# Flamingo block on one core: the self attention's score tiles from split queries and keys

## The chip, the cores and the metric

One core of a Trainium2 chip runs the whole program in one launch. The metric is device time in microseconds (us) of that core; lower is better. Three executions of the kernel before took 1384.33, 1386.4 and 1390.8 us, so the median is 1386.4 us.

## The reference, cut to what matters

The block takes x (8 batches x 512 tokens x 256) and a context, and computes a gated cross attention with 16 heads and then a gated block of self attention and a mixture of experts. The change lies in the self attention:

```python
nx = _rmsnorm(X, g1)                                  # X: (8, 512, 256) after the cross attention and a layer norm
Q = (nx @ Wq.T).reshape(B, S, H, dk).transpose(0, 2, 1, 3)   # H = 4 heads of dk = 64
Kc = nx @ Wkc.T                                       # one key head of 64 for all four query heads
Vc = nx @ Wvc.T                                       # one value head of 64
scores = jnp.einsum('bhsd,btd->bhst', Q, Kc) * scale  # scale = 64 ** -0.5
attn = jax.nn.softmax(scores, axis=-1)
out = jnp.einsum('bhst,btd->bhsd', attn, Vc)
out = out.transpose(0, 2, 1, 3).reshape(B, S, d) @ Wo.T
```

All arrays are float32.

## The kernel before, in words

Three functions run one after the other: `cross_attention` (0 to about 625 us of the span), `self_attention` (about 625 to 1010 us) and `experts` (the rest).

**Self attention.** The work of a batch is eight *units*. A unit is 128 queries of two heads: `u` runs over `hp` (the pair of heads, 0 or 1) and `t` (the block of 128 queries, 0 to 3). The two heads of a pair lie in the two halves of the 128 partitions of the query tile, 64 rows each, so the key has to lie in both halves too. `kv` holds keys in rows 0 to 63 and values in rows 64 to 127; `k_up` holds a second copy of the keys in rows 64 to 127 (lines 943 and 944, ScalarE, after the projection "K").

**Scores** (`scores`, line 1164, products at line 1174). For each unit TensorE makes two products, one for each half `a`: 64 rows of contraction, 128 queries, 512 keys, into one PSUM bank each (`ps_s[:, v % 2, a, :]`). Both operands are float32. The trace shows a float32 product of this kind as two MATMUL records (64 units x 2 = 128 records for each half), and a float32r product as one.

**Behind the scores.** VectorE takes the maximum of each tile (`maxima`, line 1034), ScalarE the exponential with its sum (`exponentials`, line 982), VectorE the reciprocal and the scaling (`norm_p`, 1041 and 1044), TensorE turns the scaled tiles (`turn`, 1146), ScalarE and VectorE copy one half each (989 and 1071), and TensorE multiplies with the values (`weigh_values`, 1160).

**The order.** Each engine runs its own list in the order written, eight steps `u` for each batch `b` (`all_bodies`: a first body for batch -1, one body for each batch, one after the last; most of them a loop). At step `u` TensorE does `turn` of unit `u`, `weigh_values` of unit `u-1` and `scores` of unit `u+3`; VectorE does `maxima` of unit `u+2`, the copy for unit `u` and `norm_p` of unit `u+1`; ScalarE copies for unit `u` and takes the exponentials of unit `u+2`.

Between these stand the *tasks* of the table `TASKS` (line 793), at places A, B and C of a step of TensorE:

```python
TASKS = {(0, "B"): ["V"], (1, "A"): ["X0"], (1, "B"): ["X1"], (2, "A"): ["W0"], (2, "B"): ["W1"],
         (3, "B"): ["Q0"], (4, "C"): ["K"], (5, "B"): ["Q1"], (6, "A"): ["Y0"],
         (6, "B"): ["Y1"], (7, "B"): ["L"]}
```

X turns the normalised input of the next batch, Q and K project queries and keys of the next batch (lines 1112 and 1107), V turns the values out of `kv` (1118), W is the output projection of the batch before (1124), Y and L its layout and logits for the experts (1130, 1136). All tasks share one PSUM bank, `ps_m`. `freed` (line 804) names the semaphore that the next task waits for before it may write the bank: after K it is `k_ready`, after Q it is `q_ready`, and ScalarE raises both when it has copied the bank out (lines 943, 944 and 947).

On VectorE the tasks' own work stands at the end of a step: `add_res` (1053) at steps 2 and 3, `normalize_moe` (1028) at step 5, `normalize` (1020) at step 6, `make_base` (1060) at step 7. On ScalarE the tasks' copies follow the exponentials of the step, and at step 4 the copy of the finished output, `copy_o` (976), stands behind the copies of K; `weigh_values` of step 5 writes the bank that `copy_o` reads, so it waits for that copy.

**Cross attention** already multiplies split operands: its queries and keys are stored as a float32r high word and a float32r low word (`q_hi`, `q_lo`, ..., lines 371 and 453), stacked along the contraction, and each score tile is one float32r product of 96 or 100 rows (lines 600 and 611).

Of the kernel before, what the change touches and what calls it, by code (L numbers as in the profile page):

```python
# [678 lines left out]
def self_attention(nc, x1, g_ffn, g1, wqT, wkvT, woT, g2, wrT, identity, key_rows, x_norm, base, x_moe,  # L679
# [6 lines left out]
    with ExitStack() as ctx:  # L686
        def sb(name, shape, dt=F32):
            return ctx.enter_context(nc.sbuf_tensor("sa_" + name, shape, dt))
# [4 lines left out]
        def sem(name):  # L693
            return ctx.enter_context(nc.semaphore("sa_" + name))
# [19 lines left out]
        xnT = sb("xnT", [P, DH, T])  # L714
        q_sb = sb("q", [P, DH, T])
        kv = sb("kv", [P, T])
        k_up = sb("k_up", [P, T])
        values = sb("values", [P, QT, KC])
# [36 lines left out]
        kv_done = sem("kv_done")  # L755
        k_ready = sem("k_ready")
        q_done = sem("q_done")
        q_ready = sem("q_ready")
        v_turned = sem("v_turned")
        v_ready = sem("v_ready")  # L760
# [38 lines left out]
        def tasks(b, u, place, lo, hi):  # L799
            for name in TASKS.get((u, place), []):  # L800
                if lo <= AHEAD[name[0]] <= hi:
                    yield name[0], int(name[1:] or 0), b + AHEAD[name[0]]

        def freed(kind, i, b):
            return {"X": (xT_copied, 2 * b + i + 1), "K": (k_ready, b + 1), "Q": (q_ready, 2 * b + i + 1),
                    "V": (v_ready, b + 1), "W": (x2_ready, 2 * b + i + 1),
                    "Y": (moe_ready, 2 * b + i + 1), "L": (logits_copied, b + 1)}[kind]
# [124 lines left out]
        def _(act):  # L932
# [3 lines left out]
            def task(kind, i, b):  # L936
# [4 lines left out]
                elif kind == "K":  # L941
                    act.wait_ge(kv_done, b + 1)
                    act.copy(kv[:, :], ps)
                    act.copy(k_up[KC:P, :], ps_m[0:KC, :]).then_inc(k_ready, 1)
                elif kind == "Q":
                    act.wait_ge(q_done, 2 * b + i + 1)
                    act.mul(q_sb[:, i, :], ps, KC ** -0.5).then_inc(q_ready, 1)
                elif kind == "V":
# [56 lines left out]
        def _(dve):  # L1005
# [17 lines left out]
            def normalize_moe(b):  # L1023
# [3 lines left out]
                for t in range(QT):  # L1027
                    dve.tensor_scalar(xn2[:, t, :], x2[:, t, :], rms2[:, 1, t:t + 1], None, ALU.mult).then_inc(xn2_ready, 1)

            def maxima(b, u):  # L1030
                g, v = unit(b, u, 2), (u + 2) % UNITS
                for a in range(2):
                    dve.wait_ge(s_ready, 2 * g + a + 1)
                    dve.tensor_reduce(neg_max[:, v % 4, a:a + 1], ps_s[:, v % 2, a, :], AX.X, ALU.max, negate=True)\  # L1034
                       .then_inc(max_done, 1)
# [29 lines left out]
            def body(b, lo, hi, prev):  # L1065
                for u in range(UNITS):
# [15 lines left out]
                    if u == 7 and lo < 0:  # L1082
                        make_base(b - 1)

            statistics(0)
# [5 lines left out]
        def _(pe):  # L1091
            pe.wait_ge(consts, 16 * 8)

            def task(kind, i, b, prev):
# [20 lines left out]
                elif kind == "V":  # L1115
                    pe.wait_ge(k_ready, b + 1)
                    for t in range(QT):
# [46 lines left out]
            def scores(b, u):  # L1164
                g, v, n = unit(b, u, 3), (u + 3) % UNITS, (u + 3) // UNITS
                hp, t = v // QT, v % QT
                if v == 0:
                    pe.wait_ge(k_ready, b + n + 1)
                if t == 0:
                    pe.wait_ge(q_ready, 2 * (b + n) + hp + 1)  # L1170
                past(pe, exp_done, 2 * g - 2)
                for a in range(2):
                    half = slice(KC * a, KC * a + KC)
                    pe.matmul(ps_s[:, v % 2, a, :], q_sb[half, hp, t * P:(t + 1) * P], (kv, k_up)[a][half, :],  # L1174
                              start=True, stop=True).then_inc(s_ready, 1)

# [795 lines left out]
```

## Time and profile before

| | |
|---|---|
| median of three executions | 1386.4 us |
| the profiled execution, its own time | 1384.47 us |
| its span (first to last instruction) | 1382.6 us |
| TensorE busy over the span | 1160.2 us (84%) |
| VectorE busy | 904.5 us (65%) |
| ScalarE busy | 673.4 us (49%) |
| GpSimd busy | 313.2 us (23%) |
| mean granted TensorE clock | 0.937 of full speed |
| self attention's score products | first 656.9 us, last 974.8 us |
| one batch of the self attention | about 39 us |

The profiled execution's own time is 1.9 us more than its span (the launch and the end lie around it) and 1.9 us less than the median. The profile names engines PE (TensorE matmuls), PEld (TensorE weight loads, which overlap matmuls), DVE (VectorE), ACT (ScalarE), POOL (GpSimd) and SP (SyncE). In a row of the timeline stand the start, the duration of the merged group in us, the engine, the line, the operation, what it writes and reads, how many instructions are merged, and in brackets the idle time of the engine before it with what ended it. The duration of a matmul record includes its way through the pipeline; what a product costs TensorE is read from one start to the next.

### The profile page before, as it was taken

The page shows a single profiled execution, that of the slowest core. Times are in us where ns is not written, and L with a number is a line of the kernel's source. Part 1 is how long each engine was busy: PE and PEld are TensorE (multiplying, and loading weights), DVE is VectorE, ACT ScalarE, POOL GpSimd, SP SyncE. Part 2 cuts the span into 40 slices and gives each one's busy share as a digit, 9 for nine tenths or more (in the row PEclk, how much of TensorE's full clock was granted, in tenths as well). Part 3 has the DMA queues.
Part 4 walks back from the last instruction along what each step waited for, and adds up shares of the span by engine and source line. Part 5 has one row for each costly group of instructions (what it writes and reads, how often), then busy time and mean ns, then how long its engine had stood idle before and what let it go on. Part 6 is the DMA issues. An engine that isn't in the chain of part 4 may idle for free. (4 is left out here: it accounts for less than half of the span.)

```text
span 1382.6 us, 23751 instructions
## 1 busy us (share of the span) xinstructions
PE 1160.2 (84%) x6564; PEld 727.2 (53%) x6565; DVE 904.5 (65%) x1999; ACT 673.4 (49%) x1465; POOL 313.2 (23%) x563
## 2 busy tenths in 40 slices
PE   4899999999999999984888998999736947999980
PEld 2344545454545454531456555566525736888860
DVE  4878777777777777701777766666566744666655
ACT  2266666666666666550555655555413423444430
POOL 1001010101001010003432123300007882444440
PEclk9699999999999999996999999999958988999995
DMA  4323232323232322102112321222388872333329
GB/s 118 68 41 77 60 77 66 75 68 72 61 85 62 84 62 62 40 31 82 47 61 93 108 70 67 91 77 78 110 242 299 263 218 81 102 98 100 98 79 362
DMA packets 111478, 139.38 MB, mean 101 GB/s; under 512 B 14529, under 2 KB 92097, under 8 KB 111425
## 3 DMA queue, kind: packets, MB, share of 16 engines
q1 hardware_dynamic: 102592, 116.50, 30.6%
q0 software_dynamic: 6528, 17.90, 3.3%
q10 hardware_dynamic: 2304, 4.33, 0.8%
q8 instruction: 27, 0.44, 0.1%
q14 instruction: 27, 0.21, 0.0%
HBM read 69.80 MB, written 45.30 MB: 83 GB/s over the span
## 5 line engine op out<-in xcount | busy, mean ns | idle before, releaser
L489 DVE TENSOR_REDUCE xa_row_max<-xa_ps_s 128x1 f32<-128x512 f32 x512 | 329.4, 686 | 140.1 <-PE xa_ps_s L600 138.9
L386 ACT ACTIVATE xa_probs<-xa_ps_t 128x512 f32<-128x512 f32 x512 | 285.2, 596 | 182.8 <-PE xa_ps_t L611 181.6
L600 PE MATMUL xa_ps_s<-xa_k_slab,xa_q_slab 96*128 96x512 f32 x512 | 247.5, 489 | 15.6 <-DVE xa_row_max L489 7.9
L611 PE MATMUL xa_ps_t<-xa_q_slab,xa_k_slab 100*128 100x512 f32 x512 | 210.4, 414 | 3.3 <-ACT xa_probs L386 3.3
L600 PEld LDWEIGHTS xa_ps_s<-xa_k_slab,xa_q_slab 96*128 96x128 f32 x512 | 99.8, 195 | 178.6 <-DVE xa_row_max L489 151.2
L1034 DVE TENSOR_REDUCE sa_neg_max<-sa_ps_s 128x1 f32<-128x512 f32 x128 | 82.4, 685 | 87.9 <-PE sa_ps_s L1174 87.9
L623 PE MATMUL xa_ps_o<-xa_probs,xa_v_aug 128*32 128x512 f32 x1024 | 136.4, 604 | 1.1 <-ACT xa_probs L386 0.9
L611 PEld LDWEIGHTS xa_ps_t<-xa_q_slab,xa_k_slab 100*128 100x128 f32 x512 | 97.0, 191 | 27.8 <-ACT xa_probs L386 15.3
L309 POOL TENSOR_TENSOR xa_tick<-xa_tick 128x1 f32<-128x1 f32 x40 | 7.7, 192 | 451.1 <-PE xa_ps_o L623 373.1
L982 ACT ACTIVATE sa_probs<-sa_ps_s,sa_neg_max 128x512 f32<-128x512 f32 x128 | 87.3, 692 | 3.0 <-DVE sa_neg_max L1034 3.0
L1146 PEld LDWEIGHTS sa_ps_p<-sa_ident,sa_probs 128*128 128x128 f32 x512 | 55.5, 141 | 49.7 <-issue 34.8
L1590 ACT ACTIVATE mo_s_act<-mo_ps_h 128x256 f32<-128x256 f32 x72 | 27.7, 384 | 107.0 <-PE mo_ps_h L1868 107.0
L888 POOL TENSOR_TENSOR sa_tick<-sa_tick 128x1 f32<-128x1 f32 x80 | 16.6, 212 | 272.2 <-DVE sa_mv L1014 153.2
L1503 POOL DMA_INDIRECT rows_x_scratch<-mo_x_rows,mo_slots x64 | 74.1, 1158 | 18.3 <-issue 17.1
L1160 PE MATMUL sa_ps_o<-sa_pT,sa_values 128*64 128x128 f32 x1024 | 70.0, 279 | 7.3 <-ACT sa_oT L976 7.3
L1503 POOL DMA_INDIRECT rows_y_scratch<-mo_stage,mo_dest_u x72 | 70.9, 985 | 16.7 <-POOL mo_tick L1500 9.8
L1174 PE MATMUL sa_ps_s<-sa_kv,sa_q 64*128 64x512 f32 x128 | 71.6, 640 | 1.4 <-ACT sa_probs L982 1.4
L1146 PE MATMUL sa_ps_p<-sa_ident,sa_probs 128*128 128x128 f32 x512 | 69.5, 279 | 3.8 <-DVE sa_probs L1044 3.6
L1174 PE MATMUL sa_ps_s<-sa_k_up,sa_q 64*128 64x512 f32 x128 | 71.6, 640 | 0.0
L1764 DVE TENSOR_TENSOR mo_h_full<-mo_s_act,mo_ps_h 128x256 f32<-128x256 f32 x72 | 30.4, 422 | 60.3 <-ACT mo_s_act L1590 60.3
L989 ACT COPY sa_pT<-sa_ps_p 128x512 f32<-128x512 f32 x64 | 37.5, 587 | 62.5 <-PE sa_ps_p L1146 61.8
L1160 PEld LDWEIGHTS sa_ps_o<-sa_pT,sa_values 128*64 128x64 f32 x1024 | 54.7, 136 | 19.4 <-issue 12.9
(204 smaller groups left out, 2260.4 us busy)
## 6 DMA issues: line engine op xcount, KB each, us to landing
mo_x_rows<-rows_x_scratch SPq DMA_DIRECT2D x72, 129.0 KB, 2.1
xa_k_slab<-xa_k_hi SPq DMA_DIRECT2D x128, 64.0 KB, 2.4
xa_q_slab<-xa_q_hi SPq DMA_DIRECT2D x64, 128.0 KB, 2.3
mo_x_rows<-x_tok_scratch SPq DMA_DIRECT2D x16, 512.0 KB, 6.2
mo_stage<-in_w13T SPq DMA_DIRECT2D x9, 512.0 KB, 5.4
xa_xt<-in_x SPq DMA_DIRECT2D x8, 512.0 KB, 3.4
xa_k_slab<-xa_k_lo SPq DMA_DIRECT2D x64, 64.0 KB, 2.3
xa_q_slab<-xa_q_lo SPq DMA_DIRECT2D x32, 128.0 KB, 2.4
```

The costliest lines, as they stand in the source:

```text
L386: act.activation(probs[:, i % 8, :], ps_t[:, i % T_BANKS, :], ACT.Exp, scale=DK ** -0.5).then_inc(exp_done, 1)
L489: dve.tensor_reduce(row_max[:, par, t, c:c + 1], ps_s[:, i % S_BANKS, :], AX.X, ALU.max).then_inc(max_done, 1)
L600: pe.matmul(ps_s[:, i % S_BANKS, :], q_slab[0:96, 2 * p + c // 2, t * P:(t + 1) * P], k_slab[0:96, HP * p + c, :], start=True, stop=True). ...
L611: pe.matmul(ps_t[:, i % T_BANKS, :], k_slab[0:100, HP * p + h, c * P:(c + 1) * P], q_slab[0:100, 2 * p + h // 2, :], start=True, stop=True ...
L623: mm = pe.matmul(ps_o[32 * j:32 * j + 32, :], v_aug[:, c, HP * p + j, :], probs[:, (HP * k + j) % 8, :], start=(c == 0), stop=(c == QT - 1 ...
L982: act.activation(probs[:, v % 4, a, :], ps_s[:, v % 2, a, :], ACT.Exp, bias=neg_max[:, v % 4, a:a + 1], scale=1.0, accum_out=r_sum[:, v % ...
L989: act.copy(pT[:, u % 2, 0, :, :].rearrange("p c q -> p (c q)"), ps_p[:, 0, :]).then_inc(p_copied[0], 1)
L1034: dve.tensor_reduce(neg_max[:, v % 4, a:a + 1], ps_s[:, v % 2, a, :], AX.X, ALU.max, negate=True)\
L1146: mm = pe.transpose(ps_p[:, a, c * P:(c + 1) * P], probs[:, u % 4, a, c * P:(c + 1) * P], ident[:, :])
L1160: mm = pe.matmul(ps_o[KC * a:KC * a + KC, t * P:(t + 1) * P], values[:, c, :], pT[:, v % 2, a, c, :], start=(c == 0), stop=(c == QT - 1), ...
L1174: pe.matmul(ps_s[:, v % 2, a, :], q_sb[half, hp, t * P:(t + 1) * P], (kv, k_up)[a][half, :], start=True, stop=True).then_inc(s_ready, 1)
L1503: pool.indirect_dma_start(dst, bass.IndirectOffsetOnAxis(ap=index, axis=0), src, None).then_inc(signal, 16)
```

## The change

Queries and keys are each kept as two float32r words: a high word, which is ScalarE's copy of the PSUM bank rounded to float32r, and a low word, which is the bank less the high word, from VectorE. A score tile is then the sum of three float32r products, accumulated in PSUM: high x high, high x low, low x high (low x low is left out). The three products of both halves alternate (`a` is the inner loop).

- ScalarE's task K makes three copies where it made two: the high keys into both halves (64 rows each), and `kv`. Its task Q writes `q_hi` in place of `q_sb`.
- VectorE gets a new function `low_words`. After K it waits for all three copies and makes two subtractions of 64 x 512; after each Q it makes one scaled subtraction of 128 x 512. It stands at the end of VectorE's steps 4 (K), 3 and 5 (Q).
- The bank `ps_m` is free after K and Q when the low word is made, no longer when the high word is; the scores wait for the low words.

```diff
@@ -712,9 +712,11 @@
         xf = sb("xf", [P, QT, D])
         xn = sb("xn", [P, QT, D])
         xnT = sb("xnT", [P, DH, T])
-        q_sb = sb("q", [P, DH, T])
+        q_hi = sb("q_hi", [P, DH, T], F32R)
+        q_lo = sb("q_lo", [P, DH, T], F32R)
         kv = sb("kv", [P, T])
-        k_up = sb("k_up", [P, T])
+        k_hi = sb("k_hi", [P, T], F32R)
+        k_lo = sb("k_lo", [P, T], F32R)
         values = sb("values", [P, QT, KC])
         neg_max = sb("neg_max", [P, 4, 2])
         probs = sb("probs", [P, 4, 2, T])
@@ -754,8 +756,10 @@
         xT_copied = sem("xT_copied")
         kv_done = sem("kv_done")
         k_ready = sem("k_ready")
+        k_lo_ready = sem("k_lo_ready")
         q_done = sem("q_done")
         q_ready = sem("q_ready")
+        q_lo_ready = sem("q_lo_ready")
         v_turned = sem("v_turned")
         v_ready = sem("v_ready")
         s_ready = sem("s_ready")
@@ -802,7 +806,7 @@
                     yield name[0], int(name[1:] or 0), b + AHEAD[name[0]]
 
         def freed(kind, i, b):
-            return {"X": (xT_copied, 2 * b + i + 1), "K": (k_ready, b + 1), "Q": (q_ready, 2 * b + i + 1),
+            return {"X": (xT_copied, 2 * b + i + 1), "K": (k_lo_ready, b + 1), "Q": (q_lo_ready, 2 * b + i + 1),
                     "V": (v_ready, b + 1), "W": (x2_ready, 2 * b + i + 1),
                     "Y": (moe_ready, 2 * b + i + 1), "L": (logits_copied, b + 1)}[kind]
 
@@ -940,11 +944,12 @@
                     act.mul(xnT[:, i, :], ps, g1_sb[:, i:i + 1]).then_inc(xT_copied, 1)
                 elif kind == "K":
                     act.wait_ge(kv_done, b + 1)
-                    act.copy(kv[:, :], ps)
-                    act.copy(k_up[KC:P, :], ps_m[0:KC, :]).then_inc(k_ready, 1)
+                    for a in range(2):
+                        act.copy(k_hi[KC * a:KC * a + KC, :], ps_m[0:KC, :]).then_inc(k_ready, 1)
+                    act.copy(kv[:, :], ps).then_inc(k_ready, 1)
                 elif kind == "Q":
                     act.wait_ge(q_done, 2 * b + i + 1)
-                    act.mul(q_sb[:, i, :], ps, KC ** -0.5).then_inc(q_ready, 1)
+                    act.mul(q_hi[:, i, :], ps, KC ** -0.5).then_inc(q_ready, 1)
                 elif kind == "V":
                     act.wait_ge(v_turned, b + 1)
                     act.copy(values[:, :, :], ps.rearrange("p (t d) -> p t d", d=2 * KC)[:, :, KC:]).then_inc(v_ready, 1)
@@ -1026,6 +1031,16 @@
                 past(dve, tok_stored, 16 * b)
                 for t in range(QT):
                     dve.tensor_scalar(xn2[:, t, :], x2[:, t, :], rms2[:, 1, t:t + 1], None, ALU.mult).then_inc(xn2_ready, 1)
+
+            def low_words(kind, i, b):
+                if kind == "K":
+                    dve.wait_ge(k_ready, 3 * b + 3)
+                    dve.tensor_tensor(k_lo[0:KC, :], ps_m[0:KC, :], k_hi[0:KC, :].bitcast(F32), ALU.subtract)
+                    dve.tensor_tensor(k_lo[KC:P, :], ps_m[0:KC, :], k_hi[0:KC, :].bitcast(F32), ALU.subtract).then_inc(k_lo_ready, 1)
+                else:
+                    dve.wait_ge(q_ready, 2 * b + i + 1)
+                    dve.scalar_tensor_tensor(out=q_lo[:, i, :], in0=ps_m[:, :], scalar=KC ** -0.5, in1=q_hi[:, i, :].bitcast(F32),
+                                             op0=ALU.mult, op1=ALU.subtract).then_inc(q_lo_ready, 1)
 
             def maxima(b, u):
                 g, v = unit(b, u, 2), (u + 2) % UNITS
@@ -1081,6 +1096,10 @@
                         normalize(b + 2)
                     if u == 7 and lo < 0:
                         make_base(b - 1)
+                    for place in "ABC":
+                        for kind, i, bb in tasks(b, u, place, lo, hi):
+                            if kind in "KQ":
+                                low_words(kind, i, bb)
 
             statistics(0)
             normalize(0)
@@ -1113,7 +1132,7 @@
                                        start=(h == 0), stop=(h == DH - 1))
                     mm.then_inc(q_done, 1)
                 elif kind == "V":
-                    pe.wait_ge(k_ready, b + 1)
+                    pe.wait_ge(k_ready, 3 * b + 3)
                     for t in range(QT):
                         mm = pe.transpose(ps[:, t * P:(t + 1) * P], kv[:, t * P:(t + 1) * P], ident[:, :])
                     mm.then_inc(v_turned, 1)
@@ -1165,14 +1184,17 @@
                 g, v, n = unit(b, u, 3), (u + 3) % UNITS, (u + 3) // UNITS
                 hp, t = v // QT, v % QT
                 if v == 0:
-                    pe.wait_ge(k_ready, b + n + 1)
+                    pe.wait_ge(k_lo_ready, b + n + 1)
                 if t == 0:
-                    pe.wait_ge(q_ready, 2 * (b + n) + hp + 1)
+                    pe.wait_ge(q_lo_ready, 2 * (b + n) + hp + 1)
                 past(pe, exp_done, 2 * g - 2)
-                for a in range(2):
-                    half = slice(KC * a, KC * a + KC)
-                    pe.matmul(ps_s[:, v % 2, a, :], q_sb[half, hp, t * P:(t + 1) * P], (kv, k_up)[a][half, :],
-                              start=True, stop=True).then_inc(s_ready, 1)
+                for n, (q, k) in enumerate(((q_hi, k_hi), (q_hi, k_lo), (q_lo, k_hi))):
+                    for a in range(2):
+                        half = slice(KC * a, KC * a + KC)
+                        mm = pe.matmul(ps_s[:, v % 2, a, :], q[half, hp, t * P:(t + 1) * P], k[half, :],
+                                       start=(n == 0), stop=(n == 2))
+                        if n == 2:
+                            mm.then_inc(s_ready, 1)
 
             def body(b, lo, hi, prev):
                 last = [t for at in PLACES for t in tasks(b - 1, *at, *prev)][-1:] if prev else []
```

## Rows read from the trace of the kernel before

**Rows 1.** The page's costliest groups: the self attention's score products, first of two halves.

```profile
L1174 PE MATMUL sa_ps_s<-sa_kv,sa_q 64*128 64x512 f32 x128 | 71.6, 640 | 1.4 <-ACT sa_probs L982 1.4
```

**Rows 2.** Busy time by stretch: us, then PE, PEld, DVE, ACT, POOL, PEclk, DMA share, GB/s.

```profile
760.00:800.00 40.00, 37.55 (x276) 24.12 (x276) 27.14 (x63) 22.49 (x57) 8.90 (x22) 1.00 0.28 93
```

**Rows 3.** Timeline, 657 to 658 and 782 to 784 us: score products, and the turn behind them.

```profile
657.39 0.59 PE L1174 MATMUL sa_ps_s<-sa_kv,sa_q 64*128 64x512 f32 x1
...
657.82 0.59 PE L1174 MATMUL sa_ps_s<-sa_kv,sa_q 64*128 64x512 f32 x1
...
782.20 0.69 PE L1174 MATMUL sa_ps_s<-sa_kv,sa_q 64*128 64x512 f32 x1
...
782.21 0.69 PE L1174 MATMUL sa_ps_s<-sa_k_up,sa_q 64*128 64x512 f32 x1
...
783.26 1.10 PE L1146 MATMUL sa_ps_p<-sa_ident,sa_probs 128*128 128x128 f32 x8
```

**Rows 4.** Timeline, 303 to 304 us, cross attention: float32r products one behind the other.

```profile
303.24 0.50 PE L600 MATMUL xa_ps_s<-xa_k_slab,xa_q_slab 96*128 96x512 f32 x1
...
303.58 0.40 PE L611 MATMUL xa_ps_t<-xa_q_slab,xa_k_slab 100*128 100x512 f32 x1
...
303.82 0.40 PE L600 MATMUL xa_ps_s<-xa_k_slab,xa_q_slab 96*128 96x512 f32 x1
```

**Rows 5.** Timeline, 765 to 777 us, self attention: task K to the second task Y.

```profile
765.51 1.98 PE L1107 MATMUL sa_ps_m<-sa_xnT,sa_wkv 128*128 128x512 f32 x4
...
767.53 0.59 ACT L943 COPY sa_kv<-sa_ps_m 128x512 f32<-128x512 f32 x1 [2.50 <-PE sa_ps_m L1107]
...
768.73 0.59 ACT L976 COPY sa_oT<-sa_ps_o 128x512 f32<-128x512 f32 x1
...
769.37 1.09 PE L1160 MATMUL sa_ps_o<-sa_pT,sa_values 128*64 128x128 f32 x16 [1.00 <-ACT sa_oT L976]
...
770.00 1.14 DVE L1028 TENSOR_SCALAR sa_xn<-sa_x,sa_rms 128x256 f32<-128x256 f32 x4
...
770.39 1.98 PE L1112 MATMUL sa_ps_m<-sa_xnT,sa_wq 128*128 128x512 f32 x4
...
772.41 0.60 ACT L947 ACTIVATE sa_q<-sa_ps_m 128x512 f32<-128x512 f32 x1 [1.26 <-PE sa_ps_m L1112]
...
773.37 1.09 PE L1146 MATMUL sa_ps_p<-sa_ident,sa_probs 128*128 128x128 f32 x8
...
773.47 1.29 DVE L1034 TENSOR_REDUCE sa_neg_max<-sa_ps_s 128x1 f32<-128x512 f32 x2 [2.33 <-PE sa_ps_s L1174]
...
774.30 0.60 PE L1130 MATMUL sa_ps_m<-sa_ident,sa_xn 128*128 128x128 f32 x4
...
774.54 0.69 ACT L982 ACTIVATE sa_probs<-sa_ps_s,sa_neg_max 128x512 f32<-128x512 f32 x1
...
774.67 0.68 DVE L1071 COPY sa_pT<-sa_ps_p 128x512 f32<-128x512 f32 x1
...
775.46 0.88 DVE L1044 TENSOR_SCALAR sa_probs<-sa_probs,sa_r_inv 128x512 f32<-128x512 f32 x2
...
775.88 0.70 ACT L954 ACTIVATE sa_moeT<-sa_ps_m,sa_g 128x512 f32<-128x512 f32 x1
...
776.26 1.38 DVE L1020 TENSOR_SCALAR sa_xn<-sa_xt,sa_mv,sa_r_small 128x256 f32<-128x256 f32 x4
...
776.63 0.66 PE L1130 MATMUL sa_ps_m<-sa_ident,sa_xn 128*128 128x128 f32 x4 [0.71 <-ACT sa_moeT L954]
```

**Rows 6.** Timeline, 761 to 763 us, self attention: after the first task Q.

```profile
761.45 0.60 ACT L947 ACTIVATE sa_q<-sa_ps_m 128x512 f32<-128x512 f32 x1 [3.21 <-PE sa_ps_m L1112]
...
762.50 1.29 DVE L1034 TENSOR_REDUCE sa_neg_max<-sa_ps_s 128x1 f32<-128x512 f32 x2 [3.13 <-PE sa_ps_s L1174]
```

**Rows 7.** Groups by line and form, 0 to 640 us, VectorE: cross attention's low words.

```profile
L453 DVE SCALAR_TENSOR_TENSOR xa_q_lo<-xa_ps_m,xa_bq,xa_q_hi 128x512 fp32r<-128x512 f32 x16 | 11.9, 743 | 2.5 <-ACT xa_q_hi L371 2.5
```

**Rows 8.** Timeline, 655 us, self attention's start: the task Q behind the first K.

```profile
654.94 1.98 PE L1112 MATMUL sa_ps_m<-sa_xnT,sa_wq 128*128 128x512 f32 x4 [1.27 <-ACT sa_k_up L944]
```

## The prediction

> **What bounds the kernel now.** I read the page first, for the weight of the score products: 128 records for each of two halves, over 64 units [rows 1]. So a float32 product is two records here. Next comes the table of busy time by stretch, for the engine that is fullest where the change acts. In 40 us of a settled batch TensorE is busy 37.55 us, VectorE 27.14 and ScalarE 22.49, at a granted clock of 1.00 [rows 2], which is the level of 2.4 GHz. TensorE bounds the self attention, and a microsecond off it should come back, unless another engine holds it up. VectorE has some 13 us of each 40 left, but in an order written by hand, so what counts is where its new work stands. That is read from the timeline: how long the scores hold TensorE [rows 3], how fast float32r products follow one another [rows 4], and who waits for whom from task K on [rows 5].
>
> **The scores.** The two halves of a product start together and run beside each other. The first pair starts at 782.20 and 782.21, the turn at 783.26 [rows 3]: a unit's scores hold TensorE 1.06 us. Where they follow one another without a break, at the start of the self attention, a record follows the last after 0.43 (657.39 and 657.82 [rows 3]), so 0.20 of the 1.06 lies around the two records, in the first weight load and the change to the turn. The cross attention's float32r products of 512 columns are one record each. They start at 303.24, 303.58 and 303.82 [rows 4]: 0.34 us to the second, with the first weight load in the open, and 0.24 from then on. If the halves still run in pairs, a unit costs 0.20 + 3 x 0.24 = 0.92 us. That is 0.14 less, and 64 x 0.14 = 9.0 us off. The bounds of a round: from below 0.215 us, half of a float32 record, less than any row shows, which makes a unit 0.20 + 3 x 0.215 = 0.845 and the gain 13.8 us; from above, no pairing (first rival). I take 0.24, from the nearest rows: the same type, length and engine.
>
> The Trainium skill (TensorE: Matmul & The Clock Gate, "Back-to-back issue gap") gives a matmul's distance at full clock as its columns over 2.4 GHz and 2.5 ns, an estimate of 0.216 us for 512 columns; by that the gain would be near the lower bound of a round, and the float32r rows here stand above it.
>
> **What ScalarE and VectorE get.** Per batch: one more copy of 64 x 512 on ScalarE (0.60 us: two take 1.20, from 767.53 to 768.73 [rows 5]), two subtractions of 64 x 512 on VectorE (0.60 each, as the 512-wide maxima take: two in 1.20), and two scaled subtractions of 128 x 512 at 0.74 [rows 7]. VectorE's sum is 2.7 us against 13 idle. The first Q's is hidden: VectorE waits there for scores anyway. The high word is copied at 761.45 for 0.60, the low word would end near 762.8, and the next maxima started at 762.50 [rows 6], so VectorE is 0.3 late. It catches up before the turn of two steps on, since it idles again while it waits for K. Bounds: nothing, and 0.3 x 7 = 2 us. I take nothing. No DMA is added or moved, and SP's and POOL's queues wait for nothing new.
>
> **The stretch behind K.** Here it is not hidden, and I walk it, with 0 at K's start, 765.51 [rows 5].
> - Before: two copies from 2.02, the output copy at 3.22, the weighing (waiting for it) at 3.86, the second Q at 4.88, the turn of step 6 at 7.86, the maxima of step 6 at 7.96, Y0 at 8.79, the exponential at 9.03, Y0's copy at 10.37, Y1 at 11.12.
> - After, ScalarE: copies at 2.02, 2.62 and 3.22, the output copy at 3.82. The weighing comes at 4.46, Q1 at 5.48, both 0.60 late; the turn of step 6, 2.98 less 0.14 behind Q1, at 8.32.
> - After, VectorE: it must wait for the third copy (ends 3.81), subtracts at 3.87 and 4.47, done at 5.16. Q1 is not held by this. But the maxima of step 5 stand behind it. Their scores were there before K, and they start at 5.07. Then by the steps between VectorE's rows: copy at 6.28 (1.20), scaling at 7.07 (0.79), normalize_moe at 7.87 (0.80), 1.14 long. The scaled tiles are there at 7.95, before the turn wants them at 8.32: no stall, with 0.37 to spare.
> - The low word of Q1 follows, 9.01 to 9.75. Y0 waits for it, since it frees the bank: 9.80, 1.0 late. The maxima of step 6 start at 9.67, 1.7 late, the exponential at 10.41 (the copy that had held it at 9.03 is done by then), Y0's copy 1.34 later at 11.75, and Y1 0.75 later at 12.50.
>
> So Y1 comes 1.4 us late. What is queued behind the waiting subtraction on VectorE is the whole step 5, and TensorE meets it at Y0 and Y1. From Y1 on TensorE and VectorE are in step as before. The saving of this step's scores is lost inside: the loss is 1.4 + 0.14 = 1.54 us a batch against a plain gain of 0.14 a unit. Seven batches have it: 10.8 us. Bounds: 0.60 a batch (only ScalarE's copy, 4.2 us) and 2.7 (third rival).
>
> **The start.** The first Q, K and Q run one after the other, and the second Q waited 1.27 us for K's copies [rows 8]. Each low word now stands in this line: 0.8 for the first Q (0.74 and a hand-over), one copy (0.60), and two subtractions (1.35): 2.7 us. Bounds 1.9 (the first Q's hidden) and 3.5.
>
> **The sum.** -9.0 + 10.8 + 2.7 = +4.5 us. The profiled execution took 1384.5, which makes 1389.0; it stands 1.9 under the median of 1386.4, so against the median 1390.9. Half a per cent, 6.9 us, is about what a measurement of this kernel can tell from no change, and 4.5 is inside. TensorE will do less, and the kernel will gain nothing by it. The case's own range, with 0.23 to 0.25 a round and 0.8 to 2.2 a batch: 1383 to 1398.
>
> **Rivals.**
> - *The halves don't pair in float32r* (the slower side). Six products one behind the other: 0.20 + 6 x 0.24 = 1.64 us a unit, 0.58 over before, 37 us. It decides from 0.28 a round: 3 x 0.28 + 0.20 is 1.04 and no gain is left. With the start's 2.7, and the stretch at half its price as TensorE is later itself, 1386.4 + 37 + 2.7 + 5 = 1431. Against it: the float32 halves start 0.01 apart, and nothing in the rows ties that to the type; for it: no row shows two float32r products side by side. Chance 0.08.
> - *The weight loads come into the open.* Each round reloads the same rows. If each cost what the first in rows 4 does, 0.34, a unit takes 3 x 0.34 + 0.10 = 1.12, 0.06 more than before: 3.8 + 10.8 + 2.7, 1404. Against it: in rows 4 the loads hide, on overlapping rows. The Trainium skill (TensorE: Matmul & The Clock Gate, "The mechanism") says that a weight load overlaps matmuls in flight only when its row group differs; by that rule this rival would hold, and rows 4 speak against it. Chance 0.07.
> - *VectorE falls one step further behind*: the spare 0.37 before the turn is gone, or the maxima of step 7 stand behind normalize. Then a pair of maxima (1.2) more is lost: 2.7 a batch, 18.9 in all; 18.9 - 9.0 + 2.7 = +12.6, 1399. Chance 0.14.
> - *The gain shows*: rounds at 0.215 and only the 0.60 of ScalarE a batch: -13.8 + 4.2 + 1.9 = -7.7, 1379. For it: TensorE is the full engine; against: VectorE's wait for K stands in its order. Chance 0.15.
> - *The change doesn't do what it says*: a float32r product of 64 rows costs the float32 price. Three rounds of 0.86 would be 1.7 us a unit more, over 100 us. The rows of the cross attention exclude nearly all of it. Chance 0.01.
>
> **How the numbers follow.** The forecast has 0.55: within half a per cent 0.45, faster 0.03, slower 0.07. The gain's case gives 0.11 faster and 0.04 same; the other four, 0.30, are slower. Together: faster 0.14, same 0.49, slower 0.37. The range runs from the gain's case, 1379, to the open weight loads, 1404; outside are the unpaired halves, the last rival and the edges, under 2 in 10. The likeliest time is 1390.9.
>
> **What would show it.** In the changed kernel's timeline: six score records a unit, in pairs 0.01 apart, rounds 0.24 apart, and 0.92 us from the first to the turn. Behind K: three copies on ScalarE, VectorE idle until they end, its next maxima 5 us after K's start, Y0 behind VectorE's low word, Y1 near 12.5. The prediction is wrong if scores take over 1 us, if the maxima of step 6 start less than 1 us late, or if Y1 comes within 0.7 us of its old place.

## The result, and the profile after

The changed kernel takes 1396.18 us (median of five, 1392.88 to 1400.94) where the kernel before takes 1386.4 (now five executions too, 1384.33 to 1390.8). The ratio is 1.0065, with a 95% interval of 1.004 to 1.009: 0.65% slower, about 9 us. The forecast was 1390.9 us, most likely within half a per cent of the kernel before; the time lies in its range, on the slower side of its likeliest case. Ratios here and below leave out two slow executions among the experiments, with a lower mean granted clock: 1910.7 us at 0.552 of full speed and 1420.41 us at 0.858.

The profiled executions, 1392.88 and 1384.47 us, are 8.4 us apart. First two groups of the kernel before's page, then of the kernel after's the busy times and the same two groups:

```profile
L1034 DVE TENSOR_REDUCE sa_neg_max<-sa_ps_s 128x1 f32<-128x512 f32 x128 | 82.4, 685 | 87.9 <-PE sa_ps_s L1174 87.9
...
L982 ACT ACTIVATE sa_probs<-sa_ps_s,sa_neg_max 128x512 f32<-128x512 f32 x128 | 87.3, 692 | 3.0 <-DVE sa_neg_max L1034 3.0
```

```profile
PE 1155.0 (83%) x6692; PEld 739.7 (53%) x6693; DVE 923.8 (66%) x2031; ACT 678.4 (49%) x1473; POOL 309.5 (22%) x563
...
L1049 DVE TENSOR_REDUCE sa_neg_max<-sa_ps_s 128x1 f32<-128x512 f32 x128 | 82.3, 685 | 37.0 <-PE sa_ps_s L1194 36.3
L987 ACT ACTIVATE sa_probs<-sa_ps_s,sa_neg_max 128x512 f32<-128x512 f32 x128 | 87.1, 689 | 16.9 <-DVE sa_neg_max L1049 16.9
```

TensorE is busy 5 us less and the kernel is longer. VectorE waited 87.9 us for scores in the kernel before; now 36.3, and ScalarE waits 16.9 us for maxima where it waited 3.0. The wait has moved: VectorE is late with the maxima.

The scores of one unit, in the timeline of the kernel after (weight loads are PEld; "x2" merges the two halves, which start together):

```profile
788.89 0.51 PE L1194 MATMUL sa_ps_s<-sa_k_hi,sa_q_hi 64*128 64x512 f32 x2
789.00 0.19 PEld L1194 LDWEIGHTS sa_ps_s<-sa_k_lo,sa_q_hi 64*128 64x128 f32 x2
...
789.23 0.40 PE L1194 MATMUL sa_ps_s<-sa_k_lo,sa_q_hi 64*128 64x512 f32 x2
789.23 0.20 PEld L1194 LDWEIGHTS sa_ps_s<-sa_k_hi,sa_q_lo 64*128 64x128 f32 x2
...
789.46 0.40 PE L1194 MATMUL sa_ps_s<-sa_k_hi,sa_q_lo 64*128 64x512 f32 x2
...
789.78 1.84 PE L1165 MATMUL sa_ps_p<-sa_ident,sa_probs 128*128 128x128 f32 x8
```

0.34, 0.23 and 0.32 to the turn: 0.89 us where it was 1.06 [rows 3]. The weight loads of the next round run beside the products, on the same rows.

The stretch behind K, in the kernel after, the timeline that answers to [rows 5]:

```profile
770.99 1.98 PE L1126 MATMUL sa_ps_m<-sa_xnT,sa_wkv 128*128 128x512 f32 x4
...
773.01 1.18 ACT L948 CAST sa_k_hi<-sa_ps_m 64x512 fp32r<-64x512 f32 x2 [2.33 <-PE sa_ps_m L1126]
774.21 0.59 ACT L949 COPY sa_kv<-sa_ps_m 128x512 f32<-128x512 f32 x1
774.70 0.59 ACT L981 COPY sa_oT<-sa_ps_o 128x512 f32<-128x512 f32 x1
774.83 0.68 DVE L1038 TENSOR_TENSOR sa_k_lo<-sa_ps_m,sa_k_hi 64x512 fp32r<-64x512 f32 x1 [3.48 <-ACT sa_kv L949]
...
775.34 1.09 PE L1179 MATMUL sa_ps_o<-sa_pT,sa_values 128*64 128x128 f32 x16 [1.50 <-ACT sa_oT L981]
...
776.25 1.29 DVE L1049 TENSOR_REDUCE sa_neg_max<-sa_ps_s 128x1 f32<-128x512 f32 x2
776.36 1.98 PE L1131 MATMUL sa_ps_m<-sa_xnT,sa_wq 128*128 128x512 f32 x4
...
779.18 1.09 PE L1165 MATMUL sa_ps_p<-sa_ident,sa_probs 128*128 128x128 f32 x8
...
780.69 1.28 DVE L1049 TENSOR_REDUCE sa_neg_max<-sa_ps_s 128x1 f32<-128x512 f32 x2
780.91 0.65 PE L1149 MATMUL sa_ps_m<-sa_ident,sa_xn 128*128 128x128 f32 x4 [0.64 <-DVE sa_q_lo L1042]
...
783.48 0.66 PE L1149 MATMUL sa_ps_m<-sa_ident,sa_xn 128*128 128x128 f32 x4 [0.90 <-ACT sa_moeT L959]
```

Less K's start: weighing 4.35, Q1 5.37, turn 8.19, maxima of step 6 at 9.70, Y0 9.92, Y1 12.49. Y1 is 1.37 late, for the 1.38 that was walked, and at 774.83 VectorE has idled 3.48 us for K's third copy.

A settled batch is the distance of two K, and the two pairs below are the kernel before and the kernel after:

```profile
808.61 1.98 PE L1107 MATMUL sa_ps_m<-sa_xnT,sa_wkv 128*128 128x512 f32 x4
...
851.72 1.98 PE L1107 MATMUL sa_ps_m<-sa_xnT,sa_wkv 128*128 128x512 f32 x4
```

```profile
815.88 1.98 PE L1126 MATMUL sa_ps_m<-sa_xnT,sa_wkv 128*128 128x512 f32 x4
...
859.15 1.98 PE L1126 MATMUL sa_ps_m<-sa_xnT,sa_wkv 128*128 128x512 f32 x4
```

43.11 and 43.27 us, +0.16. From the third K to the seventh, three profiles of each kernel repeat this: 43.10 to 43.20 before, 43.25 to 43.29 after, but for single batches in which the clock fell (last section). (The 39 us in the table above is the whole over eight batches; the first and last bodies are thinner.) So hardly any of the 9 us is lost in the loop. Where it is lost shows at the start. First the kernel before, which has the same load in front of the same statistics, and its K at 1.2 GHz; then the kernel after:

```profile
649.90 3.78 PE L1107 MATMUL sa_ps_m<-sa_xnT,sa_wkv 128*128 128x512 f32 x4 [0.69 <-ACT sa_q L947]
...
651.41 1.41 DVE L1009 BATCH_NORM_STATS2 sa_stats<-sa_xt 128x6 f32<-128x256 f32 x4 [9.95 <-DMA sa_xt<-x_scratch]
```

```profile
647.97 0.60 ACT L952 ACTIVATE sa_q_hi<-sa_ps_m 128x512 fp32r<-128x512 f32 x1 [3.93 <-PE sa_ps_m L1131]
...
649.70 1.41 DVE L1014 BATCH_NORM_STATS2 sa_stats<-sa_xt 128x6 f32<-128x256 f32 x4 [9.51 <-DMA sa_xt<-x_scratch]
...
651.49 0.66 DVE L1042 SCALAR_TENSOR_TENSOR sa_q_lo<-sa_ps_m,sa_q_hi 128x512 fp32r<-128x512 f32 x1
652.20 3.78 PE L1126 MATMUL sa_ps_m<-sa_xnT,sa_wkv 128*128 128x512 f32 x4 [4.27 <-DVE sa_q_lo L1042]
...
659.28 3.78 PE L1131 MATMUL sa_ps_m<-sa_xnT,sa_wq 128*128 128x512 f32 x4 [3.30 <-DVE sa_k_lo L1039]
...
662.99 0.79 PE L1194 MATMUL sa_ps_s<-sa_k_hi,sa_q_hi 64*128 64x512 f32 x2
```

Three things. The first low word could start when the high word ends, 648.57, but stands on VectorE behind the statistics of batch 1, which wait for a load, so K comes 3.59 us late (11.87 us after TensorE's first work in this function, for 8.28). From K to the second Q it is 7.08 us for 5.04. And the second Q takes 3.78 us where it took 1.98 [rows 8]: TensorE had idled 3.30 us, and the clock granted was still that of 1.2 GHz, as for K in both kernels; in the kernel before it had risen by then, behind 1.27 us of idling. The first score comes 22.66 us after TensorE's first work, for 15.24: +7.42.

All of the self attention, first to last record of TensorE, is 9.73 us longer: 7.42 at the start, 2.39 from the second K to the last, of which one fall of the clock makes 1.62 (last section), and -0.69 and +0.61 before and behind. Outside it the profiled execution was 1.3 us shorter.

### The profile page after: what moved, and what is told of

The parts are those of the page before. It is cut to its first block and busy times, and to the rows that moved or that the text cites. A ratio compares the mean times of both kernels' runs of the same rounds, so it can differ in the third digit from the quotient of the medians.

```text
span 1390.6 us, 24063 instructions
## 1 busy us (share of the span) xinstructions
PE 1155.0 (83%) x6692; PEld 739.7 (53%) x6693; DVE 923.8 (66%) x2031; ACT 678.4 (49%) x1473; POOL 309.5 (22%) x563
## 5 line engine op out<-in xcount | busy, mean ns | idle before, releaser
L1049 DVE TENSOR_REDUCE sa_neg_max<-sa_ps_s 128x1 f32<-128x512 f32 x128 | 82.3, 685 | 37.0 <-PE sa_ps_s L1194 36.3
L987 ACT ACTIVATE sa_probs<-sa_ps_s,sa_neg_max 128x512 f32<-128x512 f32 x128 | 87.1, 689 | 16.9 <-DVE sa_neg_max L1049 16.9
L1179 PE MATMUL sa_ps_o<-sa_pT,sa_values 128*64 128x128 f32 x1024 | 70.9, 281 | 10.8 <-ACT sa_oT L981 10.8
L1525 POOL DMA_INDIRECT rows_x_scratch<-mo_x_rows,mo_slots x64 | 73.0, 1141 | 18.3 <-issue 17.0
L1165 PEld LDWEIGHTS sa_ps_p<-sa_ident,sa_probs 128*128 128x128 f32 x512 | 56.0, 142 | 29.3 <-issue 18.3
L1890 PE MATMUL mo_ps_h<-mo_w_hi,mo_x_hi 128*128 x144 | 59.0, 410 | 6.2 <-DVE mo_x_lo L1764 4.4
L1059 DVE TENSOR_SCALAR sa_probs<-sa_probs,sa_r_inv 128x512 f32<-128x512 f32 x128 | 57.4, 491 | 2.3
```

Of the source, the lines that this page charges most:

```text
L987: act.activation(probs[:, v % 4, a, :], ps_s[:, v % 2, a, :], ACT.Exp, bias=neg_max[:, v % 4, a:a + 1], scale=1.0, accum_out=r_sum[:, v % ...
L1059: dve.tensor_scalar(probs[:, v % 4, a, :], probs[:, v % 4, a, :], r_inv[:, a:a + 1], None, ALU.mult)\
L1165: mm = pe.transpose(ps_p[:, a, c * P:(c + 1) * P], probs[:, u % 4, a, c * P:(c + 1) * P], ident[:, :])
L1179: mm = pe.matmul(ps_o[KC * a:KC * a + KC, t * P:(t + 1) * P], values[:, c, :], pT[:, v % 2, a, c, :], start=(c == 0), stop=(c == QT - 1), ...
L1525: pool.indirect_dma_start(dst, bass.IndirectOffsetOnAxis(ap=index, axis=0), src, None).then_inc(signal, 16)
L1890: mm = pe.matmul(ps_h[:, 0, u % 2, :], x[:, u % 2, h * P:(h + 1) * P], w[:, bass.ds(values[u + 2] + h * 2 * F, 2 * F)], start=(n == 0), st ...
```

## The experiments

ORDER stands for my theory, the others are its rivals. "Changed kernel" is the kernel after. Each ratio is to runs of the kernel before on the same chip (median 1389.3 us for the first four experiments, 1387.8 for the next four). Distances to the changed kernel in whole runs are differences of ratios, with its 1.0065 from the measurement above. In the diffs "..." stands for lines left out.

**High words only.** The three products all take the high words; the low words are left out, with their waits: TensorE waits for ScalarE's copies where it waited for low words. A tile is then three times the product of the high words, which is not the score.

```diff
...
-                    for place in "ABC":
-                        for kind, i, bb in tasks(b, u, place, lo, hi):
-                            if kind in "KQ":
-                                low_words(kind, i, bb)
...
-                for n, (q, k) in enumerate(((q_hi, k_hi), (q_hi, k_lo), (q_lo, k_hi))):
+                for n, (q, k) in enumerate(((q_hi, k_hi), (q_hi, k_hi), (q_hi, k_hi))):
```

> Leaves out the low words: the three products of a tile all multiply the high words, nothing is subtracted on VectorE, and the waits for low words become waits for ScalarE's copies. ORDER (my theory: the float32r products give back 0.16 us a unit, and the low words' waits, not the products, cost more than that): the scores take 0.89 us a unit, -64 x 0.17 = -11, the third copy of K costs 0.5 to 0.6 in each of 7 batches and 0.6 at the start, +4.5; about 1380 where the kernel before has 1386, and the second Q at the start runs at 0.43 us a product again. PRODUCTS (rival: time taken off TensorE does not come back, because VectorE and ScalarE set the pace of the units): no faster than the kernel before, 1386 or more.

Ratio 0.9972 (0.9949 to 0.9996). A settled batch is 42.20 us, from 853.32 to 895.52, 1.07 less than in the changed kernel, and the first score comes at 15.86: without the low words the start is back. That is 0.90 a batch under the kernel before, while the whole program is only 0.3% under it, 4 to 5 us where ORDER had 6. The low words cost 1.07 a batch and 6.8 at the start. Both terms of ORDER hold; PRODUCTS falls, by the batch more clearly than by the ratio.

**Low words made, products in float32.** The other half of the change alone.

```diff
-                for n, (q, k) in enumerate(((q_hi, k_hi), (q_hi, k_lo), (q_lo, k_hi))):
+                for q, k in ((q_hi, k_hi),):
...
-                        mm = pe.matmul(ps_s[:, v % 2, a, :], q[half, hp, t * P:(t + 1) * P], k[half, :],
+                        pe.matmul(ps_s[:, v % 2, a, :], q[half, hp, t * P:(t + 1) * P].bitcast(F32), k[half, :].bitcast(F32),
...
```

> Makes the low words and waits for them as in the changed kernel, but multiplies the high words once, in float32 (two records a product); the low words are not used. ORDER: the stretch behind K loses 1.5 us in each of 7 batches and the start 7.4, so +18: about 1404. If the start or the stretch is smaller there, the walk behind K or the reading of the start is wrong. PRODUCTS: the low words' waits hide behind a slower TensorE, so less than +9: under 1396.

Ratio 1.0102 (1.0076 to 1.0128), +14 us; its K:

```profile
822.04 1.98 PE L1126 MATMUL sa_ps_m<-sa_xnT,sa_wkv 128*128 128x512 f32 x4
...
866.53 1.98 PE L1126 MATMUL sa_ps_m<-sa_xnT,sa_wkv 128*128 128x512 f32 x4
```

44.49 us, 1.38 over the kernel before. That is Y1's 1.37: with the same scores as before, the whole delay of the stretch is in the batch. And it is 1.22 over the changed kernel, which is 7 x 0.174, as if the products gave back 0.17 in seven units of eight. The start is 23.23. From TensorE's first record to its last, the self attention is 18.3 us longer in its profile (381.7 for 363.4), one fall of the clock included. By whole runs it is less than the +18 expected: the ratio makes it 14, for the kernel before took 1389.3 us on this chip, and the expected 1404, which the median met with 1404.22, was reckoned from 1386. PRODUCTS, less than +9, falls.

**K's low word later.** The same instructions; VectorE takes the maxima of step 5 ahead of K's subtractions.

```diff
...
                     if live(u, 2, lo, hi):
                         maxima(b, u)
+                    if u == 5:
+                        for kind, i, bb in tasks(b, 4, "C", lo, hi):
+                            low_words(kind, i, bb)
...
-                            if kind in "KQ":
+                            if kind == "Q":
```

> The changed kernel with one move: VectorE takes the maxima of step 5 before K's two subtractions, no longer after. Same instructions. ORDER: the maxima of step 5 start right after K starts, step 5 on VectorE ends 1 us or more earlier, Y0 and Y1 come back by about 1 us: 7 to 8 us under the changed kernel, about 1387 to 1389 (the start, +7.4, stays). LOAD (rival: it is the 2.7 us of added work a batch on VectorE, wherever it stands): no change against the changed kernel, 1395.

Ratio 1.0016 (0.9994 to 1.0037), 7 us under the changed kernel. Its K, maxima of step 5, first subtraction, Y1 and next K:

```profile
815.63 1.98 PE L1129 MATMUL sa_ps_m<-sa_xnT,sa_wkv 128*128 128x512 f32 x4
...
815.92 1.28 DVE L1049 TENSOR_REDUCE sa_neg_max<-sa_ps_s 128x1 f32<-128x512 f32 x2
...
819.47 0.68 DVE L1038 TENSOR_TENSOR sa_k_lo<-sa_ps_m,sa_k_hi 64x512 fp32r<-64x512 f32 x1 [2.27 <-ACT sa_kv L949]
...
827.09 0.66 PE L1152 MATMUL sa_ps_m<-sa_ident,sa_xn 128*128 128x128 f32 x4 [0.71 <-ACT sa_moeT L959]
...
857.88 1.98 PE L1129 MATMUL sa_ps_m<-sa_xnT,sa_wkv 128*128 128x512 f32 x4
```

A batch is 42.25 us, Y1 comes at 11.46, and both are those of the run with high words only (42.20 and 11.44). VectorE does as much as in the changed kernel, so its added work costs next to nothing in the loop: the place in its order costs 1.0 a batch. LOAD falls.

**The start in another order.** In the first body the statistics of batch 1 go behind the first low word.

```diff
...
-                    if u == 1 and hi >= 2:
+                    if u == 1 and hi >= 2 and lo < 1:
                         statistics(b + 2)
...
                                 low_words(kind, i, bb)
+                    if u == 3 and lo == 1:
+                        statistics(b + 2)
```

> The changed kernel with one move, in the first body only: VectorE takes the statistics of batch 1 after the first Q's low word, not before. START (theory: at the start the low word stands behind statistics that wait for a load, K comes 3.6 us late for it, and TensorE, idle for so long, is granted 1.2 GHz still when the second Q comes, 1.9 us more): K comes 2.5 to 3 us earlier; whether the second Q runs at the full clock is open; 1390 to 1393, 3 to 5 us under the changed kernel. Rival: the late statistics push back the normalising of batch 1 and give it all back: no change, 1395.

Ratio 1.0033 (1.0009 to 1.0057), 4.4 us under the changed kernel; the two intervals overlap, and the start in the trace shows the gain more plainly. Its start, in the timeline:

```profile
647.69 0.69 DVE L1042 SCALAR_TENSOR_TENSOR sa_q_lo<-sa_ps_m,sa_q_hi 128x512 fp32r<-128x512 f32 x1 [8.49 <-ACT sa_q_hi L952]
648.43 1.98 PE L1128 MATMUL sa_ps_m<-sa_xnT,sa_wkv 128*128 128x512 f32 x4 [1.49 <-DVE sa_q_lo L1042]
...
653.71 3.22 PE L1133 MATMUL sa_ps_m<-sa_xnT,sa_wq 128*128 128x512 f32 x4 [3.30 <-DVE sa_k_lo L1039]
...
656.87 0.79 PE L1196 MATMUL sa_ps_s<-sa_k_hi,sa_q_hi 64*128 64x512 f32 x2
```

K comes 2.8 us earlier and runs at the full clock, the second Q still mostly at 1.2 GHz (3.22 us). The first score comes at 17.53 for 22.66, and the rival falls. That leaves 2.3 over the kernel before, near the 2.7 of the prediction, which had no statistics in it, but two shifts of the clock are in it: K takes 1.98 for 3.78, 1.8 less, and the second Q 3.22 for 1.98, 1.24 more. Without them the line of the low words is 2.85.

**All moves together.** Both moves above; ScalarE copies the finished output ahead of K's copies; the second half of the high keys is copied from the first, so that VectorE waits for two copies only.

```diff
+                    if u == 4 and lo <= 0 <= hi:
+                        copy_o(b, 0)
                     for place in "ABC":
...
-                    for a in range(2):
-                        act.copy(k_hi[KC * a:KC * a + KC, :], ps_m[0:KC, :]).then_inc(k_ready, 1)
+                    act.copy(k_hi[0:KC, :], ps_m[0:KC, :]).then_inc(k_ready, 1)
                     act.copy(kv[:, :], ps).then_inc(k_ready, 1)
+                    act.wait_ge(k_ready, 3 * b + 1)
+                    act.copy(k_hi[KC:P, :], k_hi[0:KC, :].bitcast(F32)).then_inc(k_ready, 1)
...
-                    dve.wait_ge(k_ready, 3 * b + 3)
+                    dve.wait_ge(k_ready, 3 * b + 2)
```

> The changed kernel with four moves: the maxima of step 5 before K's subtractions; in the first body the statistics after the first Q's low word; ScalarE's copy of the finished output before the copies of K; and the second half of the high keys copied from the first half, not from the bank, so that the subtractions wait for two copies only. ORDER: the second Q comes about 4.7 us after K (5.4 in the changed kernel, 4.9 before), a settled batch about 41.6 us (43.27 changed, 43.10 before), so -9 over the batches against the kernel before, and +2 to +3 left at the start: 0.5% under the kernel before. LOAD (VectorE's added 2.7 us a batch cost, wherever they stand): a batch not under 43 us, and no faster than before.

Ratio 0.9945 (0.9926 to 0.9964), 0.55% faster than the kernel before. Its K:

```profile
811.57 1.98 PE L1132 MATMUL sa_ps_m<-sa_xnT,sa_wkv 128*128 128x512 f32 x4
...
816.12 1.98 PE L1137 MATMUL sa_ps_m<-sa_xnT,sa_wq 128*128 128x512 f32 x4 [0.67 <-DVE sa_k_lo L1040]
```

The second Q comes at 4.55, the next K at 852.94: 41.37 us a batch, 1.7 under the kernel before. LOAD falls again. The first score is at 18.47, 3.2 late, a little more than the 2 to 3 expected.

**The control: the kernel before with the output copy first.** Of the diff above only the move of `copy_o(b, 0)`.

> The kernel before with one move, ScalarE's copy of the finished output before the copies of K: the control for the run above, and a test of what the second Q waits for. The weighing of step 5 no longer waits 1.0 us for that copy; the second Q comes at 3.9 us behind K where it came at 4.9, and a settled batch takes 42.1 us for 43.10: -7 us. Rival: the maxima and exponentials of step 5 hold the rest of the stretch, so the move gives less than half of this.

Ratio 0.9955 (0.9938 to 0.9972). The second Q comes at 3.82 (808.78 to 812.60), a batch takes 42.04 us (808.78 to 850.82), 1.06 less, and the rival falls; the start is 15.25. So one move of one copy brings the kernel before about as far as the change and all four moves together. The changed kernel with its moves does win the loop by 0.67 us a batch against this control, and loses 3.2 us at the start; the intervals of the two overlap, and which is the faster program is not settled.

**Two products.** The product of the low queries is left out of each tile; the low queries are still made.

```diff
-                for n, (q, k) in enumerate(((q_hi, k_hi), (q_hi, k_lo), (q_lo, k_hi))):
+                for n, (q, k) in enumerate(((q_hi, k_hi), (q_hi, k_lo))):
...
-                                       start=(n == 0), stop=(n == 2))
-                        if n == 2:
+                                       start=(n == 0), stop=(n == 1))
+                        if n == 1:
```

> Leaves out the third product of each tile (low queries x high keys); the low queries are still made and waited for. ORDER: 0.235 us a unit off TensorE, all of it given back but for the one unit of step 5 that is hidden behind VectorE: a settled batch 43.27 - 7 x 0.235 = 41.6 us. LOAD: VectorE's added work sets the batch, so less than a third of it comes back, 42.8 us or more.

Ratio 1.0024 (1.0008 to 1.0040). A batch takes 41.92 us (813.16 to 855.08), 1.35 less than in the changed kernel: not quite the 1.65 of ORDER, far more than LOAD's third (0.55). TensorE's time comes back in nearly six units of eight; at step 6 the turn now waits 0.17 us for VectorE's scaled tile, the first sign of the margin (0.37) that the prediction left there.

**Half by half.** The same six products, three of the first half and then three of the second.

```diff
-                for n, (q, k) in enumerate(((q_hi, k_hi), (q_hi, k_lo), (q_lo, k_hi))):
-                    for a in range(2):
+                for a in range(2):
+                    for n, (q, k) in enumerate(((q_hi, k_hi), (q_hi, k_lo), (q_lo, k_hi))):
```

> Same six products of a unit in another order: the three of the first half, then the three of the second. ALTERNATE (theory: products share the array only with a neighbour on the other half, and records go in order): nothing runs beside anything but one pair in the middle, the scores of a unit hold TensorE 0.2 + 5 x 0.235 to 6 x 0.235 = 1.4 to 1.6 us for 0.89, a settled batch 4 to 5 us longer, 47 to 48. AHEAD (rival: the engine takes the other half's products ahead by itself): 0.9 us a unit and 43.3 us a batch.

Ratio 1.0079 (1.0049 to 1.0109), within the noise of the changed kernel's. The timeline:

```profile
815.11 0.51 PE L1194 MATMUL sa_ps_s<-sa_k_hi,sa_q_hi 64*128 64x512 f32 x2
815.44 0.41 PE L1194 MATMUL sa_ps_s<-sa_k_lo,sa_q_hi 64*128 64x512 f32 x2
815.68 0.40 PE L1194 MATMUL sa_ps_s<-sa_k_hi,sa_q_lo 64*128 64x512 f32 x2
...
816.00 1.98 PE L1126 MATMUL sa_ps_m<-sa_xnT,sa_wkv 128*128 128x512 f32 x4
```

Still in pairs, 0.89 us from the first to K, and 43.3 us a batch. The compiled program keeps the order written, so the pairs are not the compiler's. My theory of pairing, ALTERNATE, was wrong; AHEAD holds.

**Each kernel twice more.** Both kernels unchanged, one execution each, for the falls of the clock.

> The kernel before once more, for one thing: does the granted clock fall in the middle of the settled batches? CLOCK BY THE CHANGE (theory: the fall of 3 to 4 us to 1.2 GHz that the changed kernel and the experiments with float32r scores show once or twice, 1.6 us of time each, belongs to their thinner work on TensorE): no fall between 680 and 970 us, all batches 43.1 us. CLOCK BY CHANCE: a fall in one of the batches here too.

> The kernel before a third time, same question. CLOCK BY THE CHANGE: no fall between 680 and 970 us. CLOCK BY CHANCE: a fall in one of the two or three profiles of this kernel.

> The changed kernel once more. CLOCK BY THE CHANGE: again one or two falls between 680 and 970 us, a batch of 44.9 us beside those of 43.27. CLOCK BY CHANCE: none as likely as one. The start is to be as before: K 3.6 us late, the second Q at 1.2 GHz, first score about 7.4 us later than in the kernel before.

> The changed kernel a third time, same question and same expectations as the run above: one or two falls if they belong to the change, none as likely as one if by chance; the start 7.4 us longer than in the kernel before.

Kernel before: none in one profile (1381.4 us), one in the other (1389.74 us; a batch of 44.70 beside 43.10). Changed kernel: one (1394.4) and two (1402.27). With the first profiles that is 0, 0, 1 against 1, 1, 2. That the kernel before never has one is refuted; that the change makes them more frequent fits the counts and is not shown by these six profiles. The experiments' profiles point the same way: all six with float32r scores have one or two such falls, of the two with float32 scores one has one (low words made) and one has none (the control). The start repeats: first score at 15.24, 13.45 and 15.24 before, 22.66, 22.38 and 21.83 after. In the 13.45 K too ran at the full clock (1.98 us), so the start of the kernel before itself varies by 1.8 us with the clock.

## Why the prediction was right or wrong

- **The scores.** Pairing, loads in the cover and rounds near 0.24 held. A unit takes 0.89 us, 0.03 less than the 0.92 taken, since a round is 0.23. The Trainium skill (FP8 and Floating Point Precision, "TensorE Precision Notes") says that a true float32 product makes four passes; with one pass for each float32r product, which is an estimate from it, three for four would be 0.75 of the time, and the rows have 0.70 us for 0.86, 0.81. So the estimate has the sense of the gain and overstates it.
- **The stretch behind K.** Y1 at 12.49 for 12.50 walked, Y0 9.92 for 9.80, Q1 5.37 for 5.48, the turn 8.19 for 8.32. The price, 1.54 a batch before savings, measured 1.37 + 0.17 = 1.54. The reason holds too: moving the subtraction, or dropping it, takes away all but the third copy's share.
- **A settled batch** was to be 1.4 - 7 x 0.14 = 0.4 longer and is 0.16 longer, by the 0.03 a unit above. Over the whole of the self attention without its start, the sum had +1.8 us (10.8 less 9.0); measured is +2.3, of which one fall of the clock is 1.6, so +0.7 by the mechanism.
- **The start is the step that failed.** "Each low word now stands in this line ... 2.7 us", with bounds of 1.9 and 3.5. It measured 7.4, outside them. The line of the low words was right: K to the second Q grew by 2.04 for 1.95. Missing were the queue in front of the first low word, VectorE's statistics waiting for a load (2.8 us), and the clock behind it (1.8 us). The statistics stood in the profile of the kernel before (651.41, above), and so did K at 1.2 GHz; I had walked VectorE's order in the loop and not in the first body. In the profiles the forecast's +4.5, with 4.7 more at the start, 1.1 less in the loop and 1.6 for the fall, makes the 9.7 us by which the self attention is longer. That the start's miss alone would bridge +4.5 and the ratio's 9 is in part luck: the smaller loss in the loop and the fall nearly cancel.
- **The rivals.** Unpaired halves and open weight loads are excluded by the score rows above. VectorE one step further behind did not happen: the turn of step 6 came at 8.19, not held up. "The gain shows" failed on both halves: a round took 0.23 us, not 0.215, and VectorE's wait for K cost 1.37, not 0.60.
- **The verdict.** The likeliest case, within half a per cent, was missed by little: 0.65%, interval 0.4 to 0.9. "Slower" had been given 0.37.

## What to carry to other kernels

An operation added to an engine with idle time costs by what stands behind it in that engine's order: here the same two subtractions cost 1.0 us a batch in one place and next to nothing one place later. Walk the first and the last body as closely as the loop: they have other waits in front of the same line, and an engine that idles longer there may also be granted its full clock later. And before crediting a change, give its reorderings to the old kernel too: here one copy moved brought the old kernel as far as the change with all its moves.

## What was not expected of the hardware

**TensorE pairs products of different rows by itself.** Written half by half, three of one and then three of the other, the six products start in the same pairs, 0.89 us a unit. The Trainium skill (TensorE: Matmul & The Clock Gate, "The mechanism") says that weight loads overlap only with products of another row group, and that matmuls start and end strictly in order. Here loads of the same rows run beside the products (789.00 and 789.23), and products of the other half start ahead of ones written before them; the measurement decides, for products on disjoint rows and banks.

**The clock falls inside full work.** Granted clock is the third number from the end of a row (windows of 1 us; first the kernel after, then the third profile of the kernel before):

```profile
789.00:790.00 1.00, 1.00 (x8) 0.60 (x9) 0.25 (x2) 0.19 (x1) 0.00 (x0) 0.98 0.00 0
790.00:791.00 1.00, 1.00 (x7) 1.00 (x6) 1.00 (x2) 0.19 (x1) 0.00 (x0) 0.50 0.89 306
...
793.00:794.00 1.00, 1.00 (x10) 0.55 (x6) 0.34 (x1) 0.00 (x0) 0.00 (x0) 0.81 1.04 324
```

```profile
829.00:830.00 1.00, 1.00 (x6) 0.24 (x3) 0.14 (x1) 0.00 (x0) 0.00 (x0) 0.99 0.09 32
830.00:831.00 1.00, 1.00 (x7) 1.00 (x6) 1.00 (x2) 0.26 (x1) 0.00 (x0) 0.50 1.00 319
```

From 2.4 to 1.2 GHz for under 4 us, with TensorE shown busy all the time; both times just behind task L, whose 16 products have 8 columns each, and the scores after it. The turn at 789.78 takes 1.84 us for 1.10, and the batch is 44.89 us for 43.27: 1.6 us a fall. Between 680 and 970 us the fourteen profiles have 15 such falls: 13 start 17.5 to 19.5 us behind a K and within 2 us of L's last product, the other two, both in the run with two products, about 6 us ahead of a K. Most batches have task L and no fall; so task L is not enough by itself, nor needed, and what it takes stays open.
